# Cross-attention rounds of a decoder layer: residual, normalisation, reciprocals, head transposes and output projection in other gaps

## The chip, the core and the metric

The kernel runs on one core of a Trainium2 chip. Five engines work from queues of their own, each strictly in order: TensorE (PE), VectorE (DVE), ScalarE (ACT), GpSimd (POOL) and SyncE (SP), which starts the DMAs. They meet only through semaphores. The metric is the device time of one execution in microseconds (us), lower is better.

## The reference

One decoder layer over 16 sequences of 128 tokens, width 256, float32: a gated recurrent mixer, then cross-attention, then a quantised feed-forward, each followed by residual and layer normalisation. What matters here is the attention:

```python
q = (x @ Wq).reshape(b, n, 32, 8)
k, v = jnp.split(ctx @ Wkv, 2, axis=-1)       # 32 heads of width 8
q = apply_axial_rope(q, pos_map)
k = apply_axial_rope(k, ctx_pos_map)
logits = jnp.einsum('bqhd,bkhd->bhqk', q, k) / sqrt(8)
w = jax.nn.softmax(logits, axis=-1)
attn = jnp.einsum('bhqk,bkhd->bqhd', w, v).reshape(b, n, 256)
x = _layernorm(x + attn @ Wout + bout)
```

## The kernel before

A tile `t` is one sequence (128 tokens on the 128 partitions); there are 16. The mixer comes first, the feed-forward last, and the attention between them is a software pipeline of 8 stages. At step `s` every engine runs a function `step`, in which each operation is written with a lag: `residual(6)` at step `s` works on tile `s-6`. Steps 0 to 3 run beside the mixer's end. Steps 19 to 22 (`A_ALL - FEED` on) run beside the first four steps of the feed-forward: on each engine the attention step's operations stand ahead of that step's feed-forward work. The order of calls at the end of each `step` function is the whole schedule: nothing reorders it.

The 32 heads of a tile go in four portions of 8. One call `both(lag, c, lagT, r)` on PE computes a portion of the scores of one tile (into `ps_L`, for the row maxima) and a portion of the transposed, shifted scores of another (into `ps_P`, for the exponential), 16 small matmuls in 4 pairs of lines L1052 and L1057. `ps_L` and `ps_P` exist once. So the next `both` waits until DVE has read `ps_L` (`rowmax`, L942) and ACT has read `ps_P` (`exp`, L863). A step has four rounds, called A to D here by the `both` that opens them:

- A: `both(3, 3, 4, 1)`, then `rowmax(3, 3)`; the last maxima of tile `s-3`, then `negate` (L951) makes the shifts
- B: `both(2, 0, 4, 2)`, then `rowmax(2, 0)`; ahead of it DVE copies the shifts (`maxima`, L960) that PE has transposed (L1071)
- C: `both(2, 1, 4, 3)`, then `rowmax(2, 1)`
- D: `both(2, 2, 3, 0)`, then `rowmax(2, 2)`

Other names: `values` (L1086) on PE multiplies the exponentials by V. `sums` on ACT (L872) copies its result to `PO`, `sums` on PE (L1099) transposes it into PSUM bank 7. DVE takes the `reciprocal` (L969) of the sums and scales the `heads` into `AT` (L978). PE transposes `AT` (`heads`, L1110), ACT copies that to `ATT` (`heads`, L881), PE multiplies by `WoutS` (`output`, L1120). DVE adds the `residual` (L987), POOL makes the `means` (L803, L804), ACT the `variance` (L890), POOL the standard deviation `r2std` (`deviation`, L813 and L815), DVE the `normal`isation (L996). All of `sums`, `heads` and `output` on PE go through bank 7, so each waits until the one before has been read. For the scores of later tiles ACT copies the keys (`keys`, L843) out of the product L1031, POOL rotates keys and queries (L753 to L757), DVE casts them (`KA` L918, `QA` L929), and POOL makes the low parts (`keys_low` L784, `queries_low` L794); the SP queue then transposes them by DMA. POOL's order in a step is `keys_low(1)`, `queries_low(1)`, `deviation(7)`, `keys(0)`, `queries(0)`, `means(6)`.

Of the kernel before, what the change touches and what calls it, by code (L numbers as in the profile page):

```python
# [613 lines left out]
def attention_layer(nc, ctx, res, ctx_in, B, S, D, H, HD):  # L614
# [210 lines left out]
    def scalar(act):  # L825
        def step(ph, *ts):
# [18 lines left out]
            def values(lag):  # L845

                t = ts[lag]
                if t is None:
                    return
                pairs = V[(ph - lag) % NB].rearrange("p (g e) r -> p g (e r)", e=2).rearrange("p g (e r) -> p g e r", e=4)  # L850
                act.wait_ge(kv_done, t + 1)
                wait(act, pv_done, NCH * (t - 3))
                act.activation(pairs[:, :, 0:4:3, 0:HD], ps_kv[:, D:2 * D].rearrange("p (g e d) -> p g e d", e=2, d=HD),
                               ACT.Copy).then_inc(V_done, 1)

            def exp(lag, r):

                t = ts[lag]
                if t is None:
                    return  # L860
                act.wait_ge(LT_done, NCH * t + r + 1)
                wait(act, pv_done, NCH * t + r - 1)
                act.activation(PB[r % 2][:], ps_P, ACT.Exp, scale=exp_scale[:, 0:1]).then_inc(exp_done, 1)  # L863
# [10 lines left out]
            def heads(lag):  # L874

                t = ts[lag]
                if t is None:
                    return
                act.wait_ge(aT_done, t + 1)
                wait(act, y_done, t)  # L880
                act.activation(ATT[:], ps_at, ACT.Copy).then_inc(ATT_done, 1)  # L881
# [10 lines left out]

            exp(4, 1)
            values(1)
            exp(4, 2)
            context(0)
            variance(7)
            exp(4, 3)
            keys(0)
            exp(3, 0)  # L900
            heads(5)
            sums(4)
        return step

    def vector(dve):
        dve.wait_ge(filled, 4)

        def step(ph, *ts):
# [12 lines left out]
            def queries(lag):  # L921

                t = ts[lag]
                if t is None:
                    return
                i = (ph - lag) % 2
                dve.wait_ge(rq_done, t + 1)
                wait(dve, QT_in[i], landed(t - 2, i))
                dve.tensor_copy(QA[i][:, :, 0:2 * HD].rearrange("p h (r d) -> p h r d", r=2),  # L929
                                RQ[:].rearrange("p (h d) -> p h d", d=HD).unsqueeze(2)  # L930
                                .broadcast_to([P, H, 2, HD])).then_inc(q1_done, 1)

            def rowmax(lag, c):

                t = ts[lag]
                if t is None:
                    return
                dve.wait_ge(L_done, NCH * t + c + 1)
                if c == 0:
                    wait(dve, mn_done, t)  # L940
                n, j = slots(c)
                dve.tensor_reduce(M[:, j:j + 2, n:n + 4], ps_L, AX.X, ALU.max).then_inc(max_done, 1)  # L942
# [19 lines left out]
            def reciprocal(lag):  # L962

                t = ts[lag]
                if t is None:
                    return
                dve.wait_ge(poT_done, t + 1)
                wait(dve, AT_done, t)
                dve.reciprocal(rs[:], ps_heads[:, :, HD]).then_inc(rs_done, 1)  # L969
# [11 lines left out]
            def residual(lag):  # L981

                t = ts[lag]
                if t is None:
                    return
                dve.wait_ge(y_done, t + 1)
                dve.scalar_tensor_tensor(out=Y[:, t, :], in0=ps_y, scalar=1.0, in1=X1[:, t, :], op0=ALU.mult,  # L987
                                         op1=ALU.add, accum_out=ysum[:, col(t)]).then_inc(Y_done, 1)

            def normal(lag):  # L990

                t = ts[lag]
                if t is None:
                    return
                dve.wait_ge(rstd_done, t + 1)
                dve.tensor_scalar(X2[:, t, :], Y[:, t, :], nmean[:, col(t)], rstd[:, col(t)], ALU.add,  # L996
                                  ALU.mult).then_inc(X2_done, 1)
# [1 line left out]
            rowmax(3, 3)  # L999
            negate(3)  # L1000
            keys(1)
            residual(6)
            maxima(3)
            rowmax(2, 0)
            queries(1)
            reciprocal(5)
            rowmax(2, 1)
            heads(5)
            rowmax(2, 2)
            normal(7)  # L1010
        return step

    def tensor(pe):
        def step(ph, *ts):
# [98 lines left out]
            def output(lag):  # L1113

                t = ts[lag]
                if t is None:
                    return
                pe.wait_ge(ATT_done, t + 1)
                for n in range(DC):
                    ins = pe.matmul(ps_y, ATT[:, n], WoutS[:, n], start=(n == 0), stop=(n == DC - 1))  # L1120
                ins.then_inc(y_done, 1)

            both(3, 3, 4, 1)
            values(4, 0)
            output(6)
            both(2, 0, 4, 2)
            maxima(3)
            values(4, 1)
            sums(5)
            context(0)  # L1130
            both(2, 1, 4, 3)
            values(4, 2)
            keys_values(0)
            both(2, 2, 3, 0)
            values(4, 3)
            heads(5)
        return step

    def fill_values(pool, i):
# [593 lines left out]
```

## Time and profile before

| | us |
|---|---|
| median of 3 runs | 382.83 (382.67 to 384.31) |
| the profiled execution | 386.46, its span 384.7 |
| DVE busy | 290.9 (76%) |
| PE busy | 265.4 (69%) |
| ACT busy | 238.8 (62%) |
| POOL busy | 218.1 (57%) |
| `rowmax` L942, 64 of them | 77.7 busy, 19.9 idle before them |
| `exp` L863, 64 of them | 71.5 busy, 24.5 idle before them |

The profiled execution took 3.63 us more than the median. Its rows are used for durations and differences. No engine is busy all the time, and the shares are averages over stages with different limits; the attention steps at full pipeline run from about 190 to 282 us after the span's start.

### The profile page before, as it was taken

To read this page: it belongs to the slowest core of one execution; us is meant where nothing else is said; L and a number is where in the kernel's file an instruction comes from. 1 tells how busy PE (TensorE), PEld (TensorE's weight loads), DVE (VectorE), ACT (ScalarE), POOL (GpSimd) and SP (SyncE) were. 2 spreads that over 40 slices of the span, in tenths; PEclk is the share of its full clock that TensorE was granted. 3 is DMA by queue.
4 is the path that set the end of the run, shared out by engine and by line. 5 is a ranking of instruction groups with operands and counts; after the bars stand their busy time and mean duration, and the time that the engine had idled before them with its cause. 6 is when DMAs were issued, how large, how long until landed. Compare 5 with 4: busy or idle time off the path is not lost.

```text
span 384.7 us, 9837 instructions
## 1 busy us (share of the span) xinstructions
PE 265.4 (69%) x3140; PEld 166.4 (43%) x3140; DVE 290.9 (76%) x643; ACT 238.8 (62%) x485; POOL 218.1 (57%) x531
## 2 busy tenths in 40 slices
PE   0254464747766545678888888888778677989862
PEld 0132242536554333444545455554445334645441
DVE  4926689998894543446988889899984568999972
ACT  4348264436665322246777887877776537999993
POOL 5201064464685986255777888888711223576773
PEclk9998566669998686566999999999998878999997
DMA  7992000000000033033367533333620000010111
GB/s 181 327 318 50 0 1 2 0 1 0 0 2 1 0 61 64 9 56 64 65 79 66 101 76 64 62 63 73 86 21 3 1 2 0 14 43 31 37 43 55
DMA packets 52595, 20.37 MB, mean 53 GB/s; under 512 B 41809, under 2 KB 51793, under 8 KB 52561
## 3 DMA queue, kind: packets, MB, share of 16 engines
q1 hardware_dynamic: 52560, 19.95, 24.5%
q8 instruction: 18, 0.29, 0.3%
q14 instruction: 17, 0.13, 0.1%
HBM read 9.32 MB, written 2.10 MB: 30 GB/s over the span
## 4 chain that ended last, share of the span: by engine, by line
PE 24%; DVE 19%; issue 10%; POOL 10%; ACT 5%; DMA 1%; DVEq 1%; POOLq 0%; ACTq 0%
DVE M L942 9%; PE psum L1052 5%; PE psum L1031 5%; PE psum L1086 4%; ACT PB L863 3%; PE psum L1120 3%; DVE region_q L1359 2%; PE psum L1384 2%; DVE habs L1368 1%; DMA region_t<-QA 1%; PE psum L373 1%; PE psum L1057 1%; DVE fxabs L1409 1%; DVE X L1372 1%; POOL frstd L1313 1%
## 5 line engine op out<-in xcount | busy, mean ns | idle before, releaser
L942 DVE TENSOR_REDUCE M<-psum 128x8 f32<-128x1024 f32 x64 | 77.7, 1213 | 19.9 <-PE psum L1052 19.6
L863 ACT ACTIVATE PB<-psum,exp_scale 128x1024 f32<-128x1024 f32 x64 | 71.5, 1117 | 24.5 <-PE psum L1057 23.5
L1086 PE MATMUL psum<-PB,region_g 128*32 128x128 f32 x1024 | 43.0, 286 | 5.1 <-issue 4.5
L1052 PE MATMUL psum<-kt,region_t 32*128 32x128 f16 x512 | 27.3, 228 | 21.2 <-DVE M L942 14.8
L1384 PE MATMUL psum<-FW,FXT 128*128 128x512 f16 x128 | 33.1, 405 | 6.2 <-DVE FXT L1364 3.9
L1052 PEld LDWEIGHTS psum<-kt,region_t 32*128 32x128 f16 x512 | 16.0, 97 | 47.9 <-DVE M L942 23.6
L1086 PEld LDWEIGHTS psum<-PB,region_g 128*32 128x32 f32 x1024 | 25.5, 111 | 11.4 <-issue 7.3
L1057 PE MATMUL psum<-region_t,kt 32*128 32x128 f16 x512 | 26.1, 222 | 1.0 <-ACT PB L863 1.0
L1359 DVE TENSOR_TENSOR region_q<-region_q,psum 128x512 f32<-128x512 f32 x32 | 20.6, 683 | 4.0 <-PE psum L1384 3.0
L1031 PE MATMUL psum<-WkvS,CT 128*128 128x512 f32 x32 | 22.8, 800 | 0.7 <-ACT CT L834 0.7
L1327 ACT ACTIVATE region_q<-psum,gs 128x512 f32<-128x512 f32 x32 | 20.4, 680 | 3.8 <-PE psum L1384 3.8
L1384 PEld LDWEIGHTS psum<-FW,FXT 128*128 128x128 f16 x128 | 11.9, 102 | 22.7 <-issue 8.2
L813 POOL TENSOR_TENSOR t<-y2var,eps 128x1 f32<-128x1 f32 x16 | 3.1, 191 | 32.1 <-ACT junk L890 32.1
L753 POOL TENSOR_TENSOR rkA<-KS,kcos 128x256 f32<-128x256 f32 x16 | 9.8, 614 | 19.3 <-ACT KS L843 19.3
L1341 ACT ACTIVATE region_q<-region_q,hq 128x1024 f16<-128x1024 f32 x16 | 18.4, 1148 | 2.9 <-POOL hq L1308 2.7
L382 PE MATMUL psum<-ident,U 128*128 128x128 f16 x32 | 4.2, 274 | 22.7 <-DVE U L282 16.7
L1368 DVE TENSOR_REDUCE habs<-region_q 128x1024 f32 (+1 forms) x16 | 19.5, 1216 | 0.2
L373 PE MATMUL psum<-WqS,X1T 128*128 128x256 f32 x64 | 19.4, 456 | 0.0
L1120 PE MATMUL psum<-WoutS,ATT 128*128 128x256 f32 x64 | 19.0, 421 | 0.4 <-ACT ATT L881 0.4
L247 ACT ACTIVATE SH<-H 128x512 f32<-128x512 f32 x8 | 5.0, 630 | 22.8 <-DVE H L340 22.8
L1402 PE MATMUL psum<-FW,region_g 128*128 128x256 f16 x128 | 16.8, 274 | 0.7 <-DVE X L1372 0.7
L1337 ACT ACTIVATE region_g<-psum 128x1024 f16<-128x1024 f16 x16 | 16.3, 1018 | 1.2 <-PE psum L1390 1.2
(211 smaller groups left out, 797.0 us busy)
## 6 DMA issues: line engine op xcount, KB each, us to landing
X<-in_x_dram SPq DMA_DIRECT2D x4, 512.0 KB, 8.3
out_dram<-X SPq DMA_DIRECT2D x16, 128.0 KB, 1.7
region_k<-in_L_ffn_w_gate_dram SPq DMA_DIRECT2D x1, 1024.0 KB, 11.1
region_k<-in_L_ffn_w_up_dram SPq DMA_DIRECT2D x1, 1024.0 KB, 9.4
region_k<-in_L_ffn_w_down_dram SPq DMA_DIRECT2D x1, 1024.0 KB, 10.3
CS<-in_ctx_dram SPq DMA_DIRECT2D x16, 64.0 KB, 2.2
region_w<-in_L_attn_Wi_dram SPq DMA_DIRECT2D x1, 256.0 KB, 3.8
region_w<-in_L_attn_Wf_dram SPq DMA_DIRECT2D x1, 256.0 KB, 3.3
```

Source lines behind the costliest of these rows:

```text
L373: ins = pe.matmul(ps_y[:, k], X1T[:, k, j], WqS[:, j], start=(j == 0), stop=(j == DC - 1))
L863: act.activation(PB[r % 2][:], ps_P, ACT.Exp, scale=exp_scale[:, 0:1]).then_inc(exp_done, 1)
L942: dve.tensor_reduce(M[:, j:j + 2, n:n + 4], ps_L, AX.X, ALU.max).then_inc(max_done, 1)
L1031: pe.matmul(ps_kv, CT[:], WkvS[:], start=True, stop=True).then_inc(kv_done, 1)
L1052: ins = pe.matmul(ps_L[:, b, k], QT[i][rows, n + k], KT[i][rows, n + k], start=True, stop=True, tile_position=(R * (j + b), 0))
L1057: insT = pe.matmul(ps_P[:, b, k], KT[iT][rows, nT + k], QT[iT][rows, nT + k], start=True, stop=True, tile_position=(R * (jT + b), 0))
L1086: ins = pe.matmul(ps_v[R * g:R * g + R, c], V[(ph - lag) % NB][:, h], PB[r % 2][:, g // 2, 2 * (g % 2) + e], start=(e == 0), stop=(e == 1) ...
L1120: ins = pe.matmul(ps_y, ATT[:, n], WoutS[:, n], start=(n == 0), stop=(n == DC - 1))
L1327: act.activation(SG[:, half(n)], ps_gate[n], ACT.Silu, scale=gs[:, n, col(t1_)]).then_inc(sg_done[n], 1)
L1359: dve.tensor_tensor(hh[:, half(n)], SG[:, half(n)], ps_up[n], ALU.mult).then_inc(hh_done[n], 1)
L1368: dve.tensor_reduce(habs[:, col(t1_)], hh, AX.X, ALU.max, apply_absolute_value=True).then_inc(habs_done, 1)
L1384: ins = pe.matmul(psx[n], XT[:, c], w[c][:, half(n)], start=(c == 0), stop=(c == DC - 1))
```

## The change

Operations are called at other places in the order of three engines; none is added, removed or altered. Lags change where an operation moves over a step's border: `heads` on PE and ACT from the end of step `s` (lag 5) to the first round of step `s+1` (lag 6).

```diff
@@ scalar
             exp(4, 1)
             values(1)
+            heads(6)
             exp(4, 2)
...
             exp(3, 0)
-            heads(5)
             sums(4)
@@ vector
             keys(1)
-            residual(6)
             maxima(3)
             rowmax(2, 0)
+            residual(6)
             queries(1)
+            rowmax(2, 1)
+            normal(7)
+            rowmax(2, 2)
             reciprocal(5)
-            rowmax(2, 1)
             heads(5)
-            rowmax(2, 2)
-            normal(7)
@@ tensor
             values(4, 0)
-            output(6)
+            heads(6)
             both(2, 0, 4, 2)
             maxima(3)
+            context(0)
             values(4, 1)
-            sums(5)
-            context(0)
+            output(6)
...
             values(4, 3)
-            heads(5)
+            sums(5)
```

What stands in a row on DVE in a full step, from the row maxima of round A. Before:

```order
L942 TENSOR_REDUCE M<-psum 128x2x4 x2
L951 TENSOR_SCALAR MN<-M 128x32
L918 CAST KA<-RK 128x64x8
L987 SCALAR_TENSOR_TENSOR X,y2sum<-psum,X 128x256
L960 COPY MT<-psum 32x128
L942 TENSOR_REDUCE M<-psum 128x2x4
L929 CAST QA<-RQ 128x32x16
L969 RECIPROCAL rs<-psum 128x32
L942 TENSOR_REDUCE M<-psum 128x2x4
L978 TENSOR_TENSOR AT<-psum,rs 128x256
L942 TENSOR_REDUCE M<-psum 128x2x4
L996 TENSOR_SCALAR X<-X,n2mean,r2std 128x256
```

And now, from the shift copy of round B to the maxima of the next step's round A:

```order
L960 COPY MT<-psum 32x128
L942 TENSOR_REDUCE M<-psum 128x2x4
L987 SCALAR_TENSOR_TENSOR X,y2sum<-psum,X 128x256
L929 CAST QA<-RQ 128x32x16
L942 TENSOR_REDUCE M<-psum 128x2x4
L996 TENSOR_SCALAR X<-X,n2mean,r2std 128x256
L942 TENSOR_REDUCE M<-psum 128x2x4
L969 RECIPROCAL rs<-psum 128x32
L978 TENSOR_TENSOR AT<-psum,rs 128x256
```

The residual now stands between round B's maxima and the query cast, the normalisation ahead of round D's maxima, reciprocal and heads behind them.

On PE, between the scores of round A and those of round B there stood, with the scores' own rows (L1052, L1057) around them:

```order
L1057 MATMUL psum<-region_t,kt 128x128 x2
L1086 MATMUL psum<-PB,region_g 32x128 x8
L1120 MATMUL psum<-WoutS,ATT 128x256 x2
L1052 MATMUL psum<-kt,region_t 128x128 x2
L1057 MATMUL psum<-region_t,kt 128x128 x2
```

Now the output product stands behind round B's scores:

```order
L1071 MATMUL psum<-ident,MN 32x128
L1023 MATMUL psum<-ident,CS 128x128
L1086 MATMUL psum<-PB,region_g 32x128 x8
L1120 MATMUL psum<-WoutS,ATT 128x256 x2
L1052 MATMUL psum<-kt,region_t 128x128 x2
```

It moved by one round, and the head transposes (two matmuls instead of two larger ones) took its place in round A.

At the attention's end, PE's row in steps 19 and 20, where the feed-forward begins (L1384 and L1396 are its matmuls and transposes). Before:

```order
L1110 MATMUL psum<-ident,AT 128x128 x2
L1396 MATMUL psum<-ident,FU 128x128 x2
L1120 MATMUL psum<-WoutS,ATT 128x256 x2
L1099 MATMUL psum<-ident,PO 128x128 x4
L1110 MATMUL psum<-ident,AT 128x128 x2
L1384 MATMUL psum<-FW,FXT 128x512 x8
```

Now:

```order
L1099 MATMUL psum<-ident,PO 128x128 x4
L1396 MATMUL psum<-ident,FU 128x128 x2
L1110 MATMUL psum<-ident,AT 128x128 x2
L1120 MATMUL psum<-WoutS,ATT 128x256 x2
L1099 MATMUL psum<-ident,PO 128x128 x4
L1384 MATMUL psum<-FW,FXT 128x512 x8
```

The last tile's head transposes moved from ahead of the feed-forward's L1384 to behind it, where the output product follows them at once.

## Rows read from the trace of the kernel before

**Rows 1.** Waits (engine, instruction, released by: us in total, times, longest)
```profile
POOL QA L794 <- DVE QA L929: 8.0, 15, 1.4
```

**Rows 2.** Timeline of DVE: round B's maxima, ten steps apart (start, us, instruction)
```profile
190.40 1.20 DVE L942 TENSOR_REDUCE M<-psum 128x8 f32<-128x1024 f32 x1
...
274.37 1.20 DVE L942 TENSOR_REDUCE M<-psum 128x8 f32<-128x1024 f32 x1
```

**Rows 3.** Timeline of PE in one full step, rounds A to D
```profile
212.26 0.23 PE L1052 MATMUL psum<-kt,region_t 32*128 32x128 f16 x2 [0.45 <-ACT PB L863]
...
213.58 1.13 PE L1120 MATMUL psum<-WoutS,ATT 128*128 128x256 f32 x4
214.65 0.23 PE L1052 MATMUL psum<-kt,region_t 32*128 32x128 f16 x2
...
214.99 0.66 PE L1086 MATMUL psum<-PB,region_g 128*32 128x128 f32 x16
215.57 0.66 PE L1099 MATMUL psum<-ident,PO 128*128 128x128 f32 x4
216.07 0.27 PE L1023 MATMUL psum<-ident,CS 128*128 128x128 f32 x1
216.81 0.23 PE L1052 MATMUL psum<-kt,region_t 32*128 32x128 f16 x2 [0.47 <-DVE M L942]
...
217.71 1.13 PE L1031 MATMUL psum<-WkvS,CT 128*128 128x512 f32 x2
219.02 0.23 PE L1052 MATMUL psum<-kt,region_t 32*128 32x128 f16 x2 [0.18 <-DVE M L942]
```

**Rows 4.** Timeline of DVE in the same step
```profile
214.90 0.42 DVE L987 SCALAR_TENSOR_TENSOR X<-psum,X 128x256 f32 x1 [0.32 <-PE psum L1120]
...
215.34 0.21 DVE L960 COPY MT<-psum 32x128 f16<-32x128 f16 x1
215.53 1.22 DVE L942 TENSOR_REDUCE M<-psum 128x8 f32<-128x1024 f32 x1
216.67 0.76 DVE L929 CAST QA<-RQ 128x512 f16<-128x512 f32 x1
217.35 0.34 DVE L969 RECIPROCAL rs<-psum 128x32 f32<-128x32 f32 x1
...
218.70 0.40 DVE L978 TENSOR_TENSOR AT<-psum,rs 128x256 f32<-128x256 f32 x1
```

**Rows 5.** Timeline of POOL in the same step
```profile
216.48 0.67 POOL L784 TENSOR_TENSOR KA<-RK,KA 128x256 f16<-128x256 f32 x1
217.51 0.67 POOL L794 TENSOR_TENSOR QA<-RQ,QA 128x256 f16<-128x256 f32 x1 [0.36 <-DVE QA L929]
218.14 0.19 POOL L813 TENSOR_TENSOR t<-y2var,eps 128x1 f32<-128x1 f32 x1
218.50 0.55 POOL L815 TENSOR_TENSOR r2std<-t,mhalf 128x1 f32 x1 [0.17 <-POOL t L813]
219.44 0.61 POOL L753 TENSOR_TENSOR rkA<-KS,kcos 128x256 f32<-128x256 f32 x1 [0.40 <-ACT KS L843]
```

**Rows 6.** Timeline of DVE: the query cast of the next step
```profile
225.20 0.42 DVE L929 CAST QA<-RQ 128x512 f16<-128x512 f32 x1
```

**Rows 7.** Timeline, step 18: a deviation on POOL and the normalisation that waited for it
```profile
291.85 0.55 POOL L815 TENSOR_TENSOR r2std<-t,mhalf 128x1 f32<-128x1 f32 x1
...
292.44 0.41 DVE L996 TENSOR_SCALAR X<-X,n2mean,r2std 128x256 f32<-128x256 f32 x1 [0.54 <-POOL r2std L815]
```

**Rows 8.** Timeline of PE in steps 19 to 21, beside the feed-forward's start
```profile
302.01 0.44 PE L1110 MATMUL psum<-ident,AT 128*128 128x128 f32 x2
...
302.92 1.13 PE L1120 MATMUL psum<-WoutS,ATT 128*128 128x256 f32 x4 [0.36 <-ACT ATT L881]
...
308.98 3.62 PE L1384 MATMUL psum<-FW,FXT 128*128 128x512 f16 x8
...
313.65 1.90 PE L1384 MATMUL psum<-FW,FXT 128*128 128x512 f16 x8
```

## The prediction

> **What bounds the kernel now.** I read the page first: no engine is busy over 76% of the span, so the order decides, not the work. The timeline gives the size of a full step: ten steps from the start of one round B maximum to another take 274.37 - 190.40 = 83.97 us, 8.40 us each [rows 2]. Then I measured the rounds of one step from the first matmul of one `both` to that of the next [rows 3]: A 214.65 - 212.26 = 2.39, B 2.16, C 219.02 - 216.81 = 2.21; D has what is left of the mean step, 1.64. What ends them differs. A `both` costs some 0.34 us of PE's queue (214.65 to 214.99) [rows 3] and `rowmax` 1.22 [rows 4]; from a `rowmax`'s start to the next `both` are 216.81 - 215.53 = 1.28 us [rows 3, 4]. Round A lasts longer since PE still multiplies by `WoutS`: the product starts at 213.58 and the next `both` only at 214.65, 1.07 later [rows 3]. Round B loses time on DVE: the residual, then the shift copy, stand ahead of the maxima, though the scores were ready [rows 4].
>
> **What the change takes off.** Round A: `output` (1.07) goes, the two head transposes of 0.44 come [rows 8]. PE is then done before DVE's maxima are, so the round ends on DVE. Round B: the residual (0.44 from its start to the next operation) no longer stands ahead of the shift copy [rows 4], but the copy waits for PE's transposition, so at most some 0.1 is won. By that alone round A falls from 2.39 to about 1.85. Were nothing else late, a step would take 8.40 - 0.54 - 0.1 = 7.8 us. But the operations have to fit somewhere else, and there a chain closes.
>
> **What it puts in.** I follow what each moved operation now waits for, round the loop:
> - `output` stands behind round B's scores, the context transposition and `values`. From `both` to `output` on PE: 0.34 for `both`, 0.58 for `values` (214.99 to 215.57), and between 0.13 and 0.27 for the context, whose row has 0.27 but whose neighbours overlap [rows 3]; I take 0.20: 1.12.
> - `output`'s start to the residual's start, when DVE waits for it: 214.90 - 213.58 = 1.32 [rows 3, 4].
> - residual to the query cast now right behind it: 0.44 [rows 4]; the cast itself 0.42 where nothing disturbs it [rows 6].
> - POOL waits for that cast, as it does before the change (15 times, 8.0 us in all) [rows 1]: 0.08 to the start of `queries_low`, 0.63 for it, 0.36 for the first operation of `deviation`, 0.55 for the second (217.43 to 219.05) [rows 4, 5]. Sum 1.62.
> - The normalisation needs this result and now stands ahead of round D's maxima. Result to normalisation: 292.44 - 292.40 = 0.04 [rows 7]. Operations of DVE in a row overlap by 0.07 or so (0.34 long, 0.27 to the next; 1.22 long, 1.14 to the next) [rows 4], so 0.34 for the normalisation.
> - round D's `rowmax` to the reciprocal: 1.14 [rows 4]. Heads need the reciprocal: 0.34 and a restart of some 0.05, 0.39. Heads to round A's `rowmax`: 0.40 less the overlap, 0.33 [rows 4].
> - round A's `rowmax` to round B's `both`: 1.28.
>
> Sum: 1.12 + 1.32 + 0.44 + 0.42 + 1.62 + 0.04 + 0.34 + 1.14 + 0.39 + 0.33 + 1.28 = 8.44 us. That is a closed loop through PE, DVE and POOL, once a step: the step cannot be shorter. Against 8.40 now it is +0.04. So the 0.54 of round A is not kept: it comes back in round C, where the maxima wait for residual and cast, and in round D, where they wait for the normalisation. In the kernel before the loop is open: the residual of round B is early, `rstd` comes at 219.05 and the normalisation comes only behind round D's maxima, so nothing waits [rows 5].
>
> **The disturbed normalisation.** The cast took 0.76 at 216.67, while POOL's `keys_low` ran until 217.15, and 0.42 in the next step [rows 4 to 6]; so some SBUF operations of DVE wait for POOL's, here 0.34. Now the normalisation starts just when POOL goes on to the key rotation (L753, 0.61). That needs the copied keys: 219.44 - 217.71 = 1.73 after the key product, which is 0.90 after round C's `both`, so 2.63 [rows 3, 5]. The deviation ends 1.32 + 0.44 + 0.42 + 1.62 = 3.80 after `output`'s start, and round C's `both` stands 1.07 after that: 2.73 [rows 3 to 5]. The two are 0.1 apart: POOL can be first. Lower bound of the cost: nothing. Upper bound: L753's 0.61, less the 0.05 by which it starts early and the 0.14 by which the disturbed cast (217.43) ended before 217.15 + 0.42: 0.42 a step. I take 0.16, nearer to nothing, as half the casts are not disturbed now; with the loop's 0.04 that is +0.20 a step, for ten steps +2.0 us.
>
> The Trainium skill (SBUF — State Buffer, section "Who interferes with whom") says that a cast or tensor-scalar operation in a two-port mode and a GpSimd operation take the shared ports for the whole instruction, and the other one blocks fully. This trace has 0.14 less than that for the cast at 216.67. By the page the normalisation would lose some 0.56 in every step in which POOL is first.
>
> **The first steps.** Steps 5 and 6 have no normalisation yet, so the loop is open there and round A's gain is partly kept: estimate 0.2 each, -0.4 us. Bounds: nothing, and 2 x 0.54.
>
> **The end.** In steps 19 to 22 few operations of attention stand between, and round trips are bare. In step 20 `sums` now goes straight to the feed-forward's matmuls; before, they stood behind the heads' reply from DVE. But the reciprocal of step 19 now waits until the last `values`, and DVE's scales for the feed-forward, which queue behind it, come later, and with them residual and `sums`; I count that as even, L1384 again at about 308.98. In step 21, before the change, `output` follows at once, and the next L1384 starts at 313.65 [rows 8]. Now transposes and copy of the heads stand bare ahead of it: from heads to `output` 302.92 - 302.01 = 0.91 [rows 8], and some 0.2 for the later start: +1.1 us. Bounds: nothing, where the feed-forward's chain waits elsewhere anyway, and 2.0 where it and DVE's delay add up.
>
> **Sum.** +2.0 - 0.4 + 1.1 = +2.7 us. Against the median of 382.83: 385.5. The profiled execution of 386.46 would be 389.2, its span 387.4, and a full step 8.60.
>
> **Rivals.** First, POOL is ahead of the normalisation in every step: 0.42 + 0.04 = 0.46 a step, 4.6 + 0.7 = +5.3, 388.1 us. For it speaks that POOL's next operation starts 0.04 before the end of the one ahead of it (218.14 against 217.51 + 0.67) [rows 5], against it that POOL's wait for the keys ends most idle time before L753 now [rows 5]. 0.20. By the skill's rule named above it would be ten times 0.60 and 0.7, 389.5.
>
> Second, no change: the loop has slack that my sum hides (the context costs 0.13, the cast is never disturbed) and the end's delay lies beside the feed-forward's own waits. Then a step takes 8.37, and -0.3 - 0.4 + 1.0 = +0.3: 383.1 us. For it: the loop exceeds the step now by only 0.04. 0.27.
>
> Third, faster: the loop does not close, since POOL's low parts and deviation run earlier than I have them, or the residual is not held up by `output`. Then a step has A 1.85, B 2.16, C 2.2, D 1.8, 8.0 us: ten times -0.4, with the end +0.7, -3.3: 379.5 us. The one mechanism is `output` finishing within round B; it decides from the point at which the residual starts before round C's scores are ready, that is if 1.32 falls under 1.07 + 0.4. It just does, but the cast and POOL's chain still follow it. 0.09.
>
> My forecast has the remaining 0.44. Half a per cent, 1.9 us, is about what a measurement of this kernel tells from no change: faster means under 380.9, slower over 384.7. The forecast case is slower in some nine tenths of it, the first rival in all of it, the second in one tenth: slower 0.62, same 0.29, faster 0.09. The range takes the first rival and most of the second: 382.4 to 388.6. Likeliest: 385.5.
>
> **What would show it.** Right: round A (by `both` starts) falls to some 1.9, C and D rise to 2.3 to 2.6 each; DVE's normalisation is found waiting for POOL's L815 in most full steps, by 0.4 to 0.6; POOL's wait for the query cast grows from 8.0 to over 14 us; the reciprocal no longer waits. The normalisation's duration tells the first rival: 0.7 or more throughout. At the end the second L1384 group starts later by some 1.1 us more than the loop's shift. Wrong: a full step of 8.2 or less, or a normalisation that doesn't wait; or that the TensorE clock, which is full at 212 to 221 by the 0.23 us of its matmuls [rows 3], is reduced there in the new order.

## The result and the profile after

The changed kernel takes 391.19 us (median of 6 runs, 388.61 to 394.87), the kernel before 383.91 (median of 6 runs made beside them, 382.67 to 385.04): 1.0157 times as long, with a 95% interval of 1.0094 to 1.0221. That is some 6.0 us, where +2.7 was forecast, and the time lies above the range of 382.4 to 388.6. The sign was right, the size was not. A second measurement of the same two kernels gave 1.0216 (1.0118 to 1.0315). All ratios compare the fast runs of both kernels (some executions of a kernel are over 1.5% longer), while the medians take every run, so the two need not give the same quotient (391.19 / 383.91 is 1.019). The profiled execution took 392.32 us, its span is 390.6 (forecast 387.4), against 384.7 before.

I read the same stretches as before the change. First PE, one full step from one round B `both` to the next (start, us, instruction, what ended the idle time before it):

```profile
263.48 0.23 PE L1052 MATMUL psum<-kt,region_t 32*128 32x128 f16 x2 [0.51 <-DVE M L942]
...
263.81 0.23 PE L1071 MATMUL psum<-ident,MN 128*32 128x128 f16 x1
263.97 0.33 PE L1023 MATMUL psum<-ident,CS 128*128 128x128 f32 x1
264.23 0.65 PE L1086 MATMUL psum<-PB,region_g 128*32 128x128 f32 x16
264.80 1.13 PE L1120 MATMUL psum<-WoutS,ATT 128*128 128x256 f32 x4
265.87 0.23 PE L1052 MATMUL psum<-kt,region_t 32*128 32x128 f16 x2
...
268.26 0.23 PE L1052 MATMUL psum<-kt,region_t 32*128 32x128 f16 x2 [0.36 <-DVE M L942]
...
270.46 0.23 PE L1052 MATMUL psum<-kt,region_t 32*128 32x128 f16 x2 [0.63 <-DVE M L942]
...
272.31 0.23 PE L1052 MATMUL psum<-kt,region_t 32*128 32x128 f16 x2 [0.51 <-DVE M L942]
```

By these starts round A takes 1.85 us (2.39 before, [rows 3]), B 2.39 (2.16), C 2.39 (2.21) and D 2.20. D's 1.64 in the prediction was what was left of the mean step; in the step of [rows 3] the next round A starts at 220.83, so D took 1.81 there and the step 8.57:

```profile
220.83 0.23 PE L1052 MATMUL psum<-kt,region_t 32*128 32x128 f16 x2 [0.47 <-ACT PB L863]
```

Three of the four rounds now begin when DVE has finished the maxima. The changed kernel's step is 272.31 - 263.48 = 8.83 us.

DVE in the same step shows what the maxima stand behind:

```profile
264.36 1.23 DVE L942 TENSOR_REDUCE M<-psum 128x8 f32<-128x1024 f32 x1
266.12 0.42 DVE L987 SCALAR_TENSOR_TENSOR X<-psum,X 128x256 f32 x1 [0.53 <-PE psum L1120]
...
266.47 0.42 DVE L929 CAST QA<-RQ 128x512 f16<-128x512 f32 x1
266.81 1.22 DVE L942 TENSOR_REDUCE M<-psum 128x8 f32<-128x1024 f32 x1
268.65 0.62 DVE L996 TENSOR_SCALAR X<-X,n2mean,r2std  x1 [0.63 <-POOL r2std L815]
269.19 1.21 DVE L942 TENSOR_REDUCE M<-psum 128x8 f32<-128x1024 f32 x1
```

And POOL, which closes the loop:

```profile
266.97 0.67 POOL L794 TENSOR_TENSOR QA<-RQ,QA 128x256 f16<-128x256 f32 x1 [1.42 <-DVE QA L929]
...
267.95 0.55 POOL L815 TENSOR_TENSOR r2std<-t,mhalf 128x1 f32 x1 [0.17 <-POOL t L813]
268.50 0.61 POOL L753 TENSOR_TENSOR rkA<-KS,kcos 128x256 f32<-128x256 f32 x1
```

Three engines wait in a ring: DVE 0.53 us for `output`, POOL 1.42 for the cast behind the residual, DVE 0.63 for POOL's deviation, and PE for the maxima behind each. The waits of the whole execution (engine, instruction, releaser: us, times, longest) say that this is the rule:

```profile
POOL QA L794 <- DVE QA L929: 22.4, 15, 3.1
DVE X L987 <- PE psum L1120: 10.9, 14, 2.0
DVE X L996 <- POOL r2std L815: 8.7, 13, 1.3
```

The first was 8.0 before [rows 1], also 15 times; the second 5.6 (7 times), the third 2.7 (3 times). All of it is idle time that engines pass on to one another: DVE is busy for 290.0 us, against 290.9 before.

But 8.83 is the shortest step at full clock, not what a step takes on average. From round B's maxima of step 7 to those of step 16, nine steps, go 84.04 us, 9.34 each. Two of the nine took 10.33 and 10.35. In both, TensorE's granted clock fell to half just at the output product:

```profile
243.43 1.08 PE L1086 MATMUL psum<-PB,region_g 128*32 128x128 f32 x16
244.44 2.08 PE L1120 MATMUL psum<-WoutS,ATT 128*128 128x256 f32 x4
```

The windows view (stretch, its length, busy time of PE, PEld, DVE, ACT and POOL with instructions, granted clock, DMA share, GB/s):

```profile
195.00:243.00 48.00, 38.56 (x761) 22.52 (x760) 40.34 (x71) 35.61 (x60) 38.70 (x77) 1.00 0.45 69
243.50:246.90 3.40, 3.40 (x36) 2.05 (x36) 1.57 (x4) 1.50 (x4) 0.94 (x3) 0.51 0.38 73
247.00:253.60 6.60, 5.03 (x109) 2.81 (x105) 5.77 (x11) 4.86 (x7) 5.57 (x11) 1.00 0.25 50
253.70:257.10 3.40, 3.40 (x26) 1.93 (x29) 1.42 (x2) 1.67 (x4) 1.44 (x4) 0.50 0.22 44
```

A clock of 0.51 and 0.50 is the 1.2 GHz level, 1.00 the 2.4 GHz one. Ahead of both falls the engine ran at full level and was busy most of the time (38.56 of 48.00 us, 5.03 of 6.60). The product took 2.08 instead of 1.13, and since DVE now waits for it in every step, such a stretch, with the slower `values` ahead of the product (1.08), makes this step 10.33 - 8.83 = 1.5 us longer. In the second profile of the same kernel neither stretch is there (granted clock 1.00 from 191 to 300), its nine steps take 81.25 us, 9.03 each, and its plain steps are 8.82 or 8.83 too. So the 8.83 belongs to the order, and the two stretches of half clock to one execution of it.

The nine steps of this profile add up: 84.04 - 75.55 before = 8.49 us. Of it 9 x (8.83 - 8.39) = 4.0 is the ring, 3.0 the two stretches of half clock, and 1.5 the other steps that were longer than 8.83, above all three of 9.12, 9.52 and 9.28. These are not chance: the same three steps took 8.97, 9.53 and 9.53 in the second profile. So the seven steps without half clock take 9.05 on average here, the nine of the second profile 9.03, against 8.39 before: the order costs some 0.6 a step, 0.44 of it in the plain ring. In the step of 9.52 the normalisation started 0.54 after its operand was ready, and then took 0.71; that is 0.5 of its 0.69. The other 0.2 is the `negate` of the same step (L951), which took 0.51 where it takes 0.18 in the plain step:

```profile
220.73 0.71 DVE L996 TENSOR_SCALAR X<-X,n2mean,r2std  x1 [1.02 <-POOL r2std L815]
221.36 1.21 DVE L942 TENSOR_REDUCE M<-psum 128x8 f32<-128x1024 f32 x1
...
224.46 0.51 DVE L951 TENSOR_SCALAR MN<-M 128x32 f16<-128x32 f32 x1
```

```profile
219.64 0.55 POOL L815 TENSOR_TENSOR r2std<-t,mhalf 128x1 f32 x1 [0.17 <-POOL t L813]
220.20 0.61 POOL L753 TENSOR_TENSOR rkA<-KS,kcos 128x256 f32<-128x256 f32 x1
```

The whole span, in four pieces by DVE's maxima (profile before, then after): the span's start to round B's maxima of step 7, 198.82 and 198.04, -0.8; the nine steps, +8.5; from there to the last maxima, 13.18 and 13.43, +0.3; from the last maxima to the span's end, 97.15 and 95.09, -2.1. Together +5.9. The end became shorter, where I had forecast +1.1.

### The profile page after: what moved, and what is told of

It reads as the page before. It is cut to its first block, busy times and chain, and to the rows that moved or that the text cites. A ratio compares the mean times of both kernels' runs of the same rounds, so it can differ in the third digit from the quotient of the medians.

```text
span 390.6 us, 9837 instructions
## 1 busy us (share of the span) xinstructions
PE 269.4 (69%) x3140; PEld 168.4 (43%) x3140; DVE 290.0 (74%) x643; ACT 239.9 (61%) x485; POOL 218.9 (56%) x531
## 4 chain that ended last, share of the span: by engine, by line
PE 21%; POOL 15%; DVE 15%; issue 13%; ACT 3%; DMA 1%; POOLq 1%; DVEq 1%; ACTq 0%
DVE M L942 6%; PE psum L1031 4%; PE psum L1086 4%; PE psum L1052 3%; PE psum L1120 3%; DVE region_q L1359 2%; PE psum L1384 2%; DVE habs L1368 1%; DMA region_t<-QA 1%; POOL rqA L753 1%; PE psum L373 1%; POOL rkB L754 1%; POOL QA L794 1%; ACT PB L863 1%; DVE fxabs L1409 1%
## 5 line engine op out<-in xcount | busy, mean ns | idle before, releaser
L1052 PE MATMUL psum<-kt,region_t 32*128 32x128 f16 x512 | 27.4, 229 | 27.3 <-DVE M L942 24.3
L1052 PEld LDWEIGHTS psum<-kt,region_t 32*128 32x128 f16 x512 | 16.2, 97 | 54.8 <-issue 24.0
L1384 PE MATMUL psum<-FW,FXT 128*128 128x512 f16 x128 | 33.0, 404 | 6.4 <-DVE FXT L1364 4.0
L1057 PE MATMUL psum<-region_t,kt 32*128 32x128 f16 x512 | 26.0, 221 | 0.8 <-ACT PB L863 0.7
L794 POOL TENSOR_TENSOR QA<-RQ,QA 128x256 f16<-128x256 f32 x16 | 10.7, 670 | 22.4 <-DVE QA L929 22.4
L1384 PEld LDWEIGHTS psum<-FW,FXT 128*128 128x128 f16 x128 | 12.0, 102 | 22.6 <-issue 8.1
L1120 PE MATMUL psum<-WoutS,ATT 128*128 128x256 f32 x64 | 20.2, 442 | 1.2 <-ACT ATT L881 1.2
L753 POOL TENSOR_TENSOR rkA<-KS,kcos 128x256 f32<-128x256 f32 x16 | 9.8, 614 | 13.9 <-ACT KS L843 13.6
```

Of the source, the lines that this page charges most:

```text
L1052: ins = pe.matmul(ps_L[:, b, k], QT[i][rows, n + k], KT[i][rows, n + k], start=True, stop=True, tile_position=(R * (j + b), 0))
L1057: insT = pe.matmul(ps_P[:, b, k], KT[iT][rows, nT + k], QT[iT][rows, nT + k], start=True, stop=True, tile_position=(R * (jT + b), 0))
L1384: ins = pe.matmul(psx[n], XT[:, c], w[c][:, half(n)], start=(c == 0), stop=(c == DC - 1))
```

## Experiments

Each was timed in rounds against the kernel before; the kernel before itself ran once more. "Plain step" is a full step at full clock, from one round B maximum to the next, without what makes single steps longer, so it is near the shortest; it is 8.28 to 8.54 in the profile before and 8.83 in both of after. The mean of the nine steps from step 7 to step 16 is fairer to the time, and the table has it for every profile. The first four experiments start from the changed kernel.

| profile | nine steps, us | mean | stretches of half clock in them |
|---|---|---|---|
| before; once more | 75.55; 75.88 | 8.39; 8.43 | none |
| changed; once more | 84.04; 81.25 | 9.34; 9.03 | 2; none |
| deviation first | 77.30 | 8.59 | none |
| normalisation behind | 79.07 | 8.79 | none |
| context late | 81.78 | 9.09 | 2 |
| cast first | 77.67 | 8.63 | 1 |
| both edits | 74.77 | 8.31 | none |
| residual later | 75.01 | 8.33 | none |
| before, normalisation early | 75.03 | 8.34 | none |
| last heads back | 82.36 | 9.15 | 1 |
| context in round A | 74.21 | 8.25 | none |

### Deviation ahead of the queries' low part

```diff
             keys_low(1)
-            queries_low(1)
             deviation(7)
+            queries_low(1)
             keys(0)
```

> The changed kernel with one edit: POOL makes the deviation before the low parts of the queries. Theory (closed loop output, residual, cast, low parts, deviation, normalisation): the deviation no longer waits for the cast, so the loop is opened between POOL and the normalisation; the residual still holds up round C. A full step falls from 8.83 us (full TensorE clock) to about 8.35, ten steps save some 4.8 us, the time falls from about 390 to about 385; the normalisation does not wait for L815 in full steps. Rival 1 (PE's longer round B alone is the cost): the step stays at 8.8, the time at 390. Rival 2 (the port between normalisation and key rotation): the wait goes, but the normalisation still takes 0.6; step 8.6.

Measured: 385.53 us, 1.0027 (0.9986 to 1.0068) of the kernel before. A plain step takes 8.38 to 8.41. DVE in one of them:

```profile
258.85 0.42 DVE L929 CAST QA<-RQ 128x512 f16<-128x512 f32 x1
259.19 1.21 DVE L942 TENSOR_REDUCE M<-psum 128x8 f32<-128x1024 f32 x1
260.32 0.40 DVE L996 TENSOR_SCALAR X<-X,n2mean,r2std  x1
261.08 1.22 DVE L942 TENSOR_REDUCE M<-psum 128x8 f32<-128x1024 f32 x1 [0.35 <-PE psum L1052]
```

The residual and the cast stand where they stood, the normalisation no longer waits for POOL, and round D's maxima wait for their own scores. One exchanged line on POOL, which adds and takes away no work, removes most of the loss: the ratio falls from 1.016 to 1.003, the mean of the nine steps from 9.03 to 8.59, with 8.39 before. The ring runs through POOL, as forecast. Behind it a shorter one appears, through PE and DVE alone: `both` to `output` 1.32, to the residual 1.32, to the cast 0.34, to round C's maxima 0.34, to round D's 1.89, to reciprocal, heads and round A's maxima 1.16 + 0.39 + 0.34, to the next `both` 1.28: 8.38. That is the plain step of this run. The longer steps have another wait: the queries' low parts now come later, and PE's `both` waits for the DMA that transposes them. Between 195 and 290 us:

```profile
PE psum L1052 <- DMA region_t<-QA: 3.9, 5, 1.1
```

Before the change this was 0.3 us, once.

### Normalisation behind round D's maxima

```diff
             rowmax(2, 1)
-            normal(7)
             rowmax(2, 2)
+            normal(7)
             reciprocal(5)
```

> The changed kernel with one edit: the normalisation back behind round D's maxima, ahead of the reciprocal. Theory: it does not wait any more, but its own 0.34 us stands in the chain from round D's maxima to round A's; step about 8.6 to 8.7, time about 388.5 (-1.5). Rival 1 (round B on PE alone): 390, unchanged or slower. Rival 2 (port): the 0.2 of the disturbed normalisation goes too, step 8.5, time 387.

Measured: 386.46 us, 1.0075 (1.0034 to 1.0116); a plain step is 8.67. DVE in one, whose maxima B stand at 260.12 and the next at 268.79:

```profile
262.57 1.21 DVE L942 TENSOR_REDUCE M<-psum 128x8 f32<-128x1024 f32 x1
264.46 1.22 DVE L942 TENSOR_REDUCE M<-psum 128x8 f32<-128x1024 f32 x1 [0.68 <-PE psum L1052]
265.60 0.40 DVE L996 TENSOR_SCALAR X<-X,n2mean,r2std  x1
265.92 0.35 DVE L969 RECIPROCAL rs<-psum 128x32 f32<-128x32 f32 x1
```

The normalisation waits no more in full steps, though POOL still waits 19.0 us for the cast (15 times). The ring through POOL is cut here as well, and what bounds the step is the shorter one of the run before. But now the normalisation stands in it, between round D's maxima and the reciprocal: 265.92 - 265.60 = 0.32, and 8.38 + 0.32 = 8.70, near the 8.67. So this cut takes off about half of the loss in time, not all of it.

### Context transposition behind the output product

```diff
             maxima(3)
-            context(0)
             values(4, 1)
             output(6)
+            context(0)
             both(2, 1, 4, 3)
```

> The changed kernel with one edit: PE transposes the context (L1023) behind the output product instead of ahead of the values of round B. Theory: the loop runs through this transposition (0.42 us from its start to where the values are done without it), so a full step falls by about 0.4 to 8.4 and the time by about 4 us to 386. A rival in which only POOL's part limits (low parts and deviation start when the cast ends, and PE's order does not matter): step 8.8, time 390. A rival in which PE's whole work of round B is the limit: context is still in that round, so nothing changes either.

Measured: 387.92 us, 1.0103 (1.0051 to 1.0154), and a plain step of 8.60, where 386 and 8.4 were expected. PE, from round B's `both` to the product:

```profile
261.50 0.23 PE L1052 MATMUL psum<-kt,region_t 32*128 32x128 f16 x2 [0.51 <-DVE M L942]
...
261.83 0.23 PE L1071 MATMUL psum<-ident,MN 128*32 128x128 f16 x1
261.84 0.66 PE L1086 MATMUL psum<-PB,region_g 128*32 128x128 f32 x16
262.43 1.13 PE L1120 MATMUL psum<-WoutS,ATT 128*128 128x256 f32 x4
```

262.43 - 261.50 = 0.93, where after the change it was 264.80 - 263.48 = 1.32. So the context costs 0.39 to 0.42 in front of the product, not the 0.20 I took. The step won only 0.23 of it. The rest went back at the normalisation, which came earlier and met the key rotation from its start:

```profile
266.28 0.79 DVE L996 TENSOR_SCALAR X<-X,n2mean,r2std  x1 [0.63 <-POOL r2std L815]
```

```profile
266.31 0.61 POOL L753 TENSOR_TENSOR rkA<-KS,kcos 128x256 f32<-128x256 f32 x1 [0.18 <-ACT KS L843]
```

0.79 against 0.62 is 0.17 longer, and 0.39 - 0.17 = 0.22. Two sizes that I had wrong are here in one run.

### Cast ahead of the residual

```diff
             rowmax(2, 0)
-            residual(6)
             queries(1)
+            residual(6)
             rowmax(2, 1)
```

> The changed kernel with one edit: the query cast ahead of the residual. Theory: cast, low parts and deviation no longer wait for the output product; the normalisation does not wait; round C's maxima wait for the residual alone. Full step about 8.1 to 8.2, time about 383.5 to 384, level with the kernel before. Rival 1 (round B on PE): rounds B and C unchanged, step over 8.6, time 388 or more. Rival 3 (the step is long since POOL's own work of some 7.4 us and its waits for the copied keys fill it): step 8.6 to 8.8, time 389.

Measured: 383.81 us, 1.0011 (0.9964 to 1.0059); plain steps of 8.18 to 8.35. POOL's wait for the cast is 8.3 us, as before the change, the normalisation waits 4.2 us in 8 times. The cast needs nothing of `output`; standing behind the residual it only inherited its wait. With the cast ahead, neither the wait of POOL nor the start of the cast hangs on `output`: the ring is cut at another link, and by the time the loss is gone again. The mean of its nine steps is still 8.63. One of them took 9.70, with half clock from 242.4 to 245.8, in the midst of the output product:

```profile
241.93 1.71 PE L1120 MATMUL psum<-WoutS,ATT 128*128 128x256 f32 x4
```

So a stretch of half clock on the product costs a step some 1.4 us here too, with the ring cut: the residual still stands ahead of round C's maxima and waits for the product.

### Both edits, and the residual still later

```diff
             keys_low(1)
-            queries_low(1)
             deviation(7)
+            queries_low(1)
...
             rowmax(2, 0)
-            residual(6)
             queries(1)
+            residual(6)
             rowmax(2, 1)
```

> The changed kernel with two edits: query cast ahead of the residual, and POOL's deviation ahead of the low parts of the queries. The loop is opened twice. Theory: a full step of 8.15 to 8.25 us as with the cast first alone in its undisturbed steps, but without its steps in which the normalisation waits for L815 (8 of them), so 383 us, 0.5 to 1 below the cast first alone. Rival (the port and POOL's full round set the remaining time): 384 or more.

Measured: 382.60 us, 1.0022 (0.9982 to 1.0063), plain steps of 8.19 to 8.44. With the residual behind `rowmax(2, 1)` instead of ahead of it:

> The changed kernel with the residual behind round C's maxima (and the deviation first on POOL): nothing of DVE waits for the output product ahead of round C's maxima. If what is left of the loss is the residual's wait in front of them, a full step falls to 8.1 us or less and the time to about 382.5, level with or below the kernel before. Rival: round B on PE (values, context, output: 2.4 us) is the limit by then, step 8.2 to 8.3, 384 us.

Measured: 382.42 us, 0.9996 (0.9947 to 1.0045), plain steps of 8.10 to 8.38. With the cast first alone, three versions with the ring cut have plain steps of 8.1 to 8.4, and take the same time as the kernel before within what is measured; by the mean of nine steps these two are at 8.31 and 8.33, a little under the 8.39 and 8.43 before. The rival named for the residual still later, a step of 8.2 to 8.3 that PE's round B sets, is as near to this as the theory of 8.1. So with the ring open the change is about neutral: round A's gain was real in round A, and is mostly used up by `output` and the context in round B.

### The normalisation's place alone, in the kernel before

```diff
             heads(5)
-            rowmax(2, 2)
             normal(7)
+            rowmax(2, 2)
```

> The kernel before with one part of the change alone: the normalisation ahead of round D's maxima. Residual and output stay where they were, so the cast and the deviation are early. Theory (the normalisation costs only since the chain behind the late output reaches it): its result is there at about the end of round C's maxima, it does not wait or by under 0.2 us, full steps stay at 8.3 to 8.5 us, the time within 0.5% of the kernel before. Rival (the place ahead of round D's maxima costs by itself, through its 0.4 us or the port with POOL's key rotation): 0.3 a step more, 386.

Measured: 383.12 us, 0.9996 (0.9958 to 1.0034), plain steps of 8.18 to 8.49. The place ahead of round D's maxima costs nothing as long as the residual and the cast are early. It is the combination that costs.

### The last tile's heads where they were

```diff
             values(1)
-            heads(6)
+            if not last(ts[6]):
+                heads(6)
...
             sums(4)
+            if last(ts[5]):
+                heads(5)
```

(on ACT; the same on PE, where the heads go behind `sums(5)`.)

> The changed kernel, but for the last tile alone the head transposes on PE and their copy on ACT stand at the end of step 20 as before the change. It isolates the end: in step 21 no bare round trip stands ahead of the feed-forward's matmuls. Theory (the end costs 1.1 us of its own): the time falls by 1.0 to 1.2 us against the changed kernel, full steps stay at 8.83. Rival: the feed-forward's start waits elsewhere (scales, DVE), so the time does not move, 390; or the stall for DVE in step 20 costs what step 21 saves.

Measured: 391.33 us, 1.0225 (1.0148 to 1.0302). It won nothing. In its profile the time from the last maxima to the end is 99.02 us, 3.9 more than after the change. PE at the feed-forward's start (in this kernel L1116 is `heads`, L1126 `output`, L1393 the feed-forward's product):

```profile
303.80 2.08 PE L1126 MATMUL psum<-WoutS,ATT 128*128 128x256 f32 x4
...
316.40 0.69 PE L1116 MATMUL psum<-ident,AT 128*128 128x128 f32 x2 [0.91 <-DVE AT L984]
316.88 3.62 PE L1393 MATMUL psum<-FW,FXT 128*128 128x512 f16 x8
```

The heads are again waited for (0.91) ahead of the feed-forward's product, as before the change. And a stretch of half clock (granted 0.50) lasts from 301.0 to 307.8, beginning 7.4 us after the start of the last maxima, and takes in the product at 303.80. In the profiles of the old order one begins 7.5 to 8.0 us after the last maxima too, three of three; in the nine profiles in which the last heads stand in their new place there is none (granted clock 1.00 in the same part). So the expectation was wrong in sign in this profile: at the end the new place of the heads is no loss. How the place brings the slow stretch about is not shown. The profiled execution took 394.35 us, its span of 392.6 is 2.0 longer than the first of after: 3.9 more at the end, 1.7 less in the nine steps, which have one stretch of half clock instead of two. The medians, 391.33 and 391.19, show no difference.

### Both kernels once more

The kernel before, one more execution:

> The kernel before, unaltered, for a second look. It tells which rows of its first profile are chance: full steps should again last 8.3 to 8.5 us at full TensorE clock, POOL's wait for the cast about 8 us. Open is where the stretches at half clock fall: in the first profile none fell between 190 and 295 us, in that of the changed kernel two did, and they made two steps 1.5 us longer each. If the changed order draws them there, this profile has none again; if their place is chance, it may have one.

Its nine steps take 75.88 us (75.55 in the first profile), its end 97.42 (97.15). And the changed kernel, timed again:

> The changed kernel, unaltered, for a second profile and time on the chip of the next two. Both profiles of the kernel before had no stretch at half TensorE clock between 190 and 293 us and one at 293 to 299; the changed kernel's had two, at 243 and 253. If the order decides where they fall, this profile has them at 243 and 253 again and none at 293 to 303, and the two steps they fall in last 10.3 us; if chance, they are elsewhere. Full steps at full clock 8.8 to 8.9, the normalisation 0.5 to 0.6; ratio 1.015.

Measured: 392.50 us, 1.0216 (1.0118 to 1.0315). POOL's wait for the cast is 19.8 us in 15 times, the normalisation's 8.7 in 13, the end 95.08. The plain step, the waits and the shorter end repeat; the stretches of half clock at 243.4 and 253.7 don't. Its span is 388.9.

### Context transposition in round A

It starts from the version with the residual still later, and takes the context out of round B: its transposition goes behind the heads in round A, where PE waits for DVE anyway, and ACT's `values`, the copy of V out of the key-value product, goes to the place behind `exp(3, 0)`, one step earlier. The context is then loaded one tile earlier, and beside the mixer ACT's wait for the copied values moves with it (both not shown in the cut below, nor the two edits of the version it starts from).

```diff
 # PE
             values(4, 0)
             heads(6)
+            context(0)
             both(2, 0, 4, 2)
             maxima(3)
-            context(0)
             values(4, 1)
 # ACT
             exp(4, 1)
-            values(1)
             heads(6)
...
             exp(3, 0)
+            values(0)
             sums(4)
```

> The residual behind round C's maxima and the deviation first on POOL, as in the run before, and the context's transposition moved on to round A, behind the head transposes, with what that needs: ACT copies the values out of the key-value product at the end of the same step, and SP loads the context one tile ahead. Round B on PE loses 0.42 us of its 2.4. If PE's round B is what limits there, a full step falls from 8.2 to 7.8 and the time by some 4 us to 378 to 379. Rival: POOL's own round of about 7.5 us with its waits for keys and cast is the limit, and the step stays at 8.1 to 8.2, 382 us.

Measured: 381.32 us (377.92 to 383.23), 0.9946 (0.9911 to 0.9980) of the kernel before: some 2.1 us faster, where 378 to 379 was expected and the rival had 382. Beside the changed kernel's 392.50 of the same rounds it is 2.8% faster by the medians (381.32 / 392.50 = 0.972). Plain steps take 7.96 to 8.14 (7.8 was expected, 8.1 to 8.2 by the rival, in which POOL's own round is the limit), the mean of nine is 8.25. What limits it now was not tested. DVE in one that takes 8.14:

```profile
260.12 1.22 DVE L942 TENSOR_REDUCE M<-psum 128x8 f32<-128x1024 f32 x1
...
263.32 0.64 DVE L996 TENSOR_SCALAR X<-X,n2mean,r2std  x1
263.88 1.21 DVE L942 TENSOR_REDUCE M<-psum 128x8 f32<-128x1024 f32 x1
```

The normalisation waits for nobody; it is still stretched, to 0.64, beside POOL's `queries_low`. The 8.0 a step of the forecast's third rival is reached in single steps, but not in the mean, and only after three further edits.

## Why the prediction was right and wrong, step by step

**The ring: right.** It was named with its members and its order, and each is in the trace: the residual waits for `output`, the cast stands behind it, POOL waits for the cast (22.4 us, over the 14 named), the normalisation waits in all nine full steps, by 0.44 to 1.02 (0.4 to 0.6 named), A falls to 1.85, C and D rise (B rises too, from 2.16 to 2.39, which was not named). Cutting it at POOL or ahead of the residual takes most or all of the loss away, cutting it at the normalisation about half; that is shown by three runs. The second rival (slack hides it) and the third (the ring doesn't close) are out.

**`both` to `output`: mis-sized.** 1.12 was taken, 1.32 measured. 0.20 for the context was the failing term. On PE's queue L1071, the transposition of the shifts, takes 263.97 - 263.81 = 0.16 when the context's follows it, and the context 0.26. Before the change, and in the third experiment, L1071 was followed by `values` and took 0.01 (261.83 to 261.84). I had priced the context by its old neighbours, four transpositions of one kind, and the shifts' transposition at nothing.

**Result to normalisation to maxima: mis-sized.** 0.04 + 0.34 + 0.16 for the disturbance were taken; 268.50 to 269.19 is 0.69, so the disturbance cost 0.31. I gave it 0.16, since half of the casts were undisturbed before the change. But the cast met POOL by chance, while here one operation of POOL starts both: the end of L815 releases the normalisation and lets L753 start. In the plain step POOL was first, 268.50 against 268.65, and so it was in eight of the nine full steps. The bounds, nothing and 0.42, held in the plain steps but not in the step of 9.52, where from 220.19 to 221.36 go 1.17, 0.79 more than undisturbed. The term was also looked for at the normalisation alone, while the `negate` of 0.51 above is another operation of DVE that took longer.

The Trainium skill (SBUF — State Buffer, section "Who interferes with whom") has a tensor-scalar operation in a two-port mode and a GpSimd operation exclude each other for the whole instruction. The start at 220.73, close to the end of L753 at 220.81, fits it. The other row does not fit in full: with L753 ending at 269.11 and 0.41 for the normalisation itself it would end at 269.52, and it ended at 269.27. In place of the 0.56 that the prediction worked out by this rule, 0.31 a plain step was measured.

**The other terms: right within 0.1.** `output` to residual 1.32, residual to cast 0.35 (0.44 taken), cast and low parts to the result 266.47 to 268.50 = 2.03 (0.42 + 1.62 taken), round D's maxima to the next `both` of round B 269.19 to 272.31 = 3.12 (3.14 taken). 1.32 + 1.32 + 0.35 + 2.03 + 0.69 + 3.12 = 8.83, instead of 8.60.

**The mean step: not considered.** I multiplied the plain step by ten. The mean of nine is 9.34 in one profile and 9.03 in the other. Even at full clock it is 9.03 to 9.05, 0.2 over the plain step, and the longer steps are the same ones in both profiles. Where half clock falls on `output` it adds 1.5 to a step. Whether that is more than in the old order is not shown: none fell into the full steps of its three profiles, and with the ring cut one still cost 1.4. I had named the clock at the end of the prediction as what could make it wrong, and gave it no price, though in the profile before one such product of 2.08 stands:

```profile
295.93 2.08 PE L1120 MATMUL psum<-WoutS,ATT 128*128 128x256 f32 x4
```

**The first steps: small.** -0.4 was taken, -0.8 read in the first pair of profiles; but the start of step 7 differs by more than that between the profiles of one kernel (196.63 and 198.82 before the change), so nothing can be said on it.

**The end: wrong in sign.** The piece that I priced is there, smaller: from the first feed-forward group to the second it was 4.67 [rows 8]; now:

```profile
314.81 3.62 PE L1384 MATMUL psum<-FW,FXT 128*128 128x512 f16 x8
318.44 0.43 PE L1110 MATMUL psum<-ident,AT 128*128 128x128 f32 x2
319.34 1.13 PE L1120 MATMUL psum<-WoutS,ATT 128*128 128x256 f32 x4 [0.47 <-ACT ATT L881]
320.31 1.03 PE L1384 MATMUL psum<-FW,FXT 128*128 128x512 f16 x4
```

5.50, so +0.83 for +1.1. What I called even, from step 20's `values` to the first group, is even: 307.23 to 314.81 is 7.58, before 301.44 to 308.98, 7.54. What I did not look at is ahead of these and behind them. From the last maxima to step 20's `values` it is 11.72 now and was 13.89, and from the second group to the end 70.29 instead of 71.05. Of the 2.17 in the first, 0.95 is the product at 295.93 (2.08 for 1.13) and 0.35 the two `values` around it (0.82 and 0.83 for 0.65), slowed by the stretch of half clock that all profiles with the old place of the last heads have there: 1.3. The end took 96.3 to 97.4 us in the three profiles of the old order and 99.0 with the last heads alone put back, 94.4 to 95.1 in the nine others. That the end is shorter is shown; why, only for the 1.3, and not why the stretch went.

**The sum.** The step of the prediction that failed is the price of the loop: +0.20 a step was put in, the plain step rose by 0.44 (context and shift transposition 0.20 too low, disturbed normalisation 0.15 too low) and the mean step at full clock by 0.6. In spans: forecast +2.7, measured +5.9. The loop with the border to the last maxima gave +8.7 for +2.0, the start -0.8 for -0.4, the end -2.1 for +1.1. The two errors, in the loop and at the end, had opposite signs. The first rival's 388.1 was nearer, and its condition, POOL first, held in eight of nine full steps. But POOL first cost 0.31 in the plain step, not 0.42, and the normalisation took 0.47 to 0.84 (0.62 in the middle), not 0.7 or more throughout; the context's 0.20 and the rest of the mean it doesn't explain.

## What to carry to other kernels

When an operation is moved behind another engine's result in a strictly ordered queue, list what stands behind it in that queue and follow each one until the path comes back: a step may be bound by a ring of waits through three engines of which none is busy over three quarters of the time, and the cure is to cut the cheapest link (here one line on POOL), not necessarily to speed anything up. Price the ring at what its members cost in their new neighbourhood, not the old one, and take the mean over several steps, not the shortest one: here the steps at full clock were 0.2 longer on average than the plain ring, in both profiles alike. Add a term for the clock as well where a long product stands on the path. And where a change moves work at the pipeline's end, read the whole stretch to the end of the span, not only the gap that the moved operation fills.

## What the runs showed of the hardware

- In the full steps (190 to 285 us) short stretches of half clock (granted 0.50) lie in five of thirteen profiles, one to three in each, and their places differ between two executions of the same kernel: 243.4 and 253.7 in one of the changed kernel, none in the other. None of the five is of the old order, which has three profiles; whether that is chance is not shown. They take `output` from 1.13 to 2.08 us. The runs of the ten changed kernels spread by 5 to 8 us.
- In all four profiles with the last heads in their old place one begins 7.4 to 8.0 us after the start of the last maxima, in none of the nine others.
- A small f16 transposition (L1071) takes 0.01 us of PE's queue ahead of the f32 products of `values` and 0.16 ahead of an f32 transposition of 128x128.
- DVE's normalisation took between 0.40 and 0.86 us for the same shape; it took 0.62 with POOL's key rotation beside it from 0.15 before its start, 0.79 with one that started 0.03 after it, and 0.41 with none. Its median went from 0.41 before the change to 0.49 after.
